# With one score piece, VectorE finishes the block in front before it takes up the new scores

## What was changed

In a step whose new block has one score piece, three engines get another order; the instructions are the same. On VectorE `ep_bs` and `ep_d` go in front of `score_out` and `row_max`, then `ep_e` and `ep_c` follow, and `p_lo` comes last. On ScalarE `stat_3` and `finish` (which is `stat_4` and `scale`) go in front of `probabilities`. On SyncE `transpose_q` is issued before `transpose_p`, as in all other steps. The branches for `K == 0` go: the loop ends at i = NCH - 2, where K is never 0. Nothing moves on TensorE and GpSimd.

```diff
--- before.py
+++ after.py
@@ -653,15 +653,10 @@
                     load_x(s + 1, 6)
                     transpose(s + 1, 5)
                     load_x(s + 1, 7)
-                if n_pieces(i + 1) > 1:
-                    if i:
-                        transpose_q(s, i - 1)
+                if i:
+                    transpose_q(s, i - 1)
+                if i + 1 < NCH:
                     transpose_p(s, i + 1)
-                else:
-                    if i + 1 < NCH:
-                        transpose_p(s, i + 1)
-                    if i:
-                        transpose_q(s, i - 1)
                 if nxt and i == NCH:
                     for e in range(H_UP, EC):
                         load_ring(item["KG", s + 1, 0, 0, e])
@@ -1125,16 +1120,13 @@
                 K = n_pieces(i + 1)
                 if 0 <= i - 1 < NCH:
                     stat_1(s, i - 1)
-                if K == 1:
-                    probabilities(s, i + 1)
-                if K == 0 and i - 1 < NCH:
+                if K == 1 and 0 <= i - 1:
                     stat_3(s, i - 1)
                 if 0 <= i - 2 < NCH:
                     finish(s, i - 2)
-                if K and 0 <= i - 1 < NCH:
+                if K > 1 and 0 <= i - 1:
                     stat_3(s, i - 1)
-                if K > 1:
-                    probabilities(s, i + 1)
+                probabilities(s, i + 1)
                 if nxt and i in (NCH - 4, NCH - 3):
                     norm(s + 1, 2 * (i - NCH + 4))
                     norm(s + 1, 2 * (i - NCH + 4) + 1)
@@ -1443,22 +1435,21 @@
                 if e1:
                     ep_a(s, i - 1)
                     ep_b(s, i - 1)
-                if K == 1:
-
-                    score_out(s, i + 1, 0)
-                    row_max(s, i + 1)
-                if K == 0 and e1:
-
+                if K == 1 and e1:
                     ep_bs(s, i - 1)
-                    ep_c(s, i - 1)
                 if e2:
                     ep_d(s, i - 2)
                 if K == 1:
-                    p_lo(s, i + 1)
-                if K and e1:
+                    score_out(s, i + 1, 0)
+                    row_max(s, i + 1)
+                if K > 1 and e1:
                     ep_bs(s, i - 1)
                 if e2:
                     ep_e(s, i - 2)
+                if K == 1:
+                    if e1:
+                        ep_c(s, i - 1)
+                    p_lo(s, i + 1)
                 if K > 1:
 
                     score_out(s, i + 1, 0)
@@ -1472,8 +1463,6 @@
                     p_lo(s, i + 1)
                     if nxt and i in (NCH - 4, NCH - 3):
                         norm_a(s + 1, 1 + 2 * (i - NCH + 4))
-                elif K and e1:
-                    ep_c(s, i - 1)
             if nxt:
                 ep_a(s, NCH - 2)
                 norm_a(s + 1, 5)
```

More of the change, by code:

```diff
@@ L1445, in dve @@
                     ep_b(s, i - 1)
+                if K == 1 and e1:
+                    ep_bs(s, i - 1)
+                if e2:
+                    ep_d(s, i - 2)
                 if K == 1:
@@ L1449, in dve @@
                     row_max(s, i + 1)
-                if K == 0 and e1:
-                    ep_bs(s, i - 1)
-                    ep_c(s, i - 1)
-                if e2:
-                    ep_d(s, i - 2)
-                if K == 1:
-                    p_lo(s, i + 1)
-                if K and e1:
+                if K > 1 and e1:
                     ep_bs(s, i - 1)
```

## The program it belongs to

```python
def layer(x):                                    # x: 16 sequences of 2048 rows of 1024
    h = layernorm(x)
    q, k, v = h @ WQ.T, h @ WK.T, h @ WV.T
    scores = (q @ k.T) / 32                      # causal: a row sees itself and earlier rows
    x = x + layernorm(softmax(scores) @ v)
    h = rms_norm(layernorm(x))
    scale = 127 / clip(max(abs(h)), 1e-5)        # one scale for each row
    hq = round(h * scale) / scale
    return x + layernorm(hq @ (w_int8 * weight_scale).T + bias)
```

## Where the time went without the edit

| | us |
|---|---|
| median of 3 runs (1580.06 to 1682.64) | 1580.2 |
| the profiled execution, its own time | 1582.54 |
| its span on the slowest core (core 3); all cores 1568.7 to 1581.5 | 1581.5 |
| PE busy | 1534.2 (97%) |
| DVE busy | 824.5 (52%) |
| ACT busy | 437.6 (28%) |
| POOL busy | 349.4 (22%) |

### Its profile

The page is one execution under the profiler, slowest core; times in us unless marked ns, Lnnn a source line. Parts: engine busy times, 40 slices in busy tenths (PEclk is TensorE's granted clock), DMA queues, the critical chain, the costliest instruction groups (busy, mean ns, idle before and its releaser), DMA issues.

```text
span 1581.5 us, 21786 instructions; the slowest of 8 cores (1568.7 to 1581.5 us)
## 1 busy us (share of the span) xinstructions
PE 1534.2 (97%) x7360; PEld 712.0 (45%) x7360; DVE 824.5 (52%) x1602; ACT 437.6 (28%) x814; POOL 349.4 (22%) x285
## 2 busy tenths in 40 slices
PE   7999999999999999999999999999999999999994
PEld 3444444444444444445444444444444454444441
DVE  4646544221334666566785754221325566656566
ACT  4543453222211122212433354222211221122121
POOL 0315820520110101011331850340020011101021
PEclk9999999999999999999999999999999999999997
DMA  8988896112343434335897589312152534435341
GB/s 234 239 229 254 242 241 211 54 66 89 115 121 61 102 91 105 87 89 131 184 245 185 175 205 239 102 54 93 63 166 52 123 72 96 108 85 106 79 106 53
DMA packets 226557, 211.66 MB, mean 134 GB/s; under 512 B 176528, under 2 KB 176528, under 8 KB 226448
## 3 DMA queue, kind: packets, MB, share of 16 engines
q1 hardware_dynamic: 198112, 133.19, 35.6%
q10 hardware_dynamic: 19264, 44.05, 8.8%
q0 software_dynamic: 9072, 33.03, 6.8%
HBM read 122.16 MB, written 45.09 MB: 106 GB/s over the span
## 4 chain that ended last, share of the span: by engine, by line
PE 79%; DVE 8%; DMA 5%; issue 4%; ACT 3%; SPq 1%; DVEq 0%; ACTq 0%
PE ps L861 7%; PE ps L859 7%; PE ps L860 7%; PE ps L840 6%; PE ps L842 6%; PE ps L844 6%; PE ps L818 6%; PE ps L819 6%; PE ps L820 6%; PE ps L894 6%; PE ps L880 5%; PE ps L882 5%; PE ps L881 5%; DMA qt<-qn 2%; SPq L500 1%
## 5 line engine op out<-in xcount | busy, mean ns | idle before, releaser
L859 PE MATMUL ps<-kg,qb 128*128 128x512 bf16 (+3 forms) x640 | 219.2, 347 | 0.0
L860 PE MATMUL ps<-kg,qb 128*128 128x512 bf16 (+3 forms) x640 | 219.2, 347 | 0.0
L861 PE MATMUL ps<-kg,qb 128*128 128x512 bf16 (+3 forms) x640 | 218.9, 347 | 0.0
L765 POOL TENSOR_TENSOR yy<-xc,yy 128x1024 f32<-128x1024 f32 x31 | 72.8, 2349 | 654.3 <-ACT yy L1071 654.3
L881 PE MATMUL ps<-v,pt 128*128 128x512 bf16 x544 | 206.2, 379 | 0.0
L882 PE MATMUL ps<-v,pt 128*128 128x512 bf16 x544 | 206.2, 379 | 0.0
L880 PE MATMUL ps<-v,pt 128*128 128x512 bf16 x544 | 206.2, 379 | 0.0
L894 PE MATMUL ps<-wfb,qt 128*128 128x512 bf16 x512 | 121.8, 393 | 23.8 <-DMA qt<-qn 22.8
L950 ACT ACTIVATE stc<-stc,c 128x1 f32<-128x1 f32 x96 | 28.2, 294 | 384.7 <-DVE stc L1322 206.2
L1218 DVE TENSOR_TENSOR kg<-ps,kg 128x512 bf16<-128x512 f32 x64 | 43.9, 688 | 144.1 <-ACT kg L1000 143.9
L1049 ACT ACTIVATE row<-row,stc 128x1024 f32<-128x1024 f32 (+7 forms) x48 | 43.1, 899 | 246.9 <-DVE stc L1300 246.9
(11 more groups left out here) (181 smaller groups left out, 2741.0 us busy)
## 6 DMA issues: line engine op xcount, KB each, us to landing
ring<-wv_s ACTq DMA_DIRECT2D x56, 512.0 KB, 4.5
qb<-q_s SPq DMA_DIRECT2D x32, 512.0 KB, 4.3
xc<-x POOLq DMA_DIRECT2D x31, 512.0 KB, 4.9
out<-yy POOLq DMA_DIRECT2D x31, 512.0 KB, 5.6
ring<-h_s ACTq DMA_DIRECT2D x28, 512.0 KB, 3.9
xin<-x SPq DMA_DIRECT2D x24, 512.0 KB, 5.0
wv_s<-vso SPq DMA_DIRECT2D x4, 1792.0 KB, 11.0
q_s<-ko SPq DMA_DIRECT2D x12, 512.0 KB, 5.0
```

The lines of the kernel that those rows point to most:

```text
L859: T.matmul(ps[:, 0:w], qh, kh, start=(j == 0), stop=False)
L860: T.matmul(ps[:, 0:w], qh, kl, start=False, stop=False)
L861: t = T.matmul(ps[:, 0:w], ql, kh, start=False, stop=(j == EC - 1 and k + 1 < len(ws)))
```

## Expected

TensorE, busy 1534.2 of 1581.5 us, was taken to bound the kernel. Step 9's 4.60 + 4.50 less step 5's 0.2 gave 8.9 us off 1582.5, 1573.6, and 2.3 lower as median: 1571.3, range 1567 to 1579.

## Measured

New time over old: 0.9952, so close to no change.

The changed kernel takes 1572.13 us (median of 5 runs, 1570.21 to 1573.87), against 1580.2 before. The ratio is 0.9952 with a 95% interval of 0.994 to 0.9964: 0.5% faster, clear of the scatter, and within the 2% that count as the same. The forecast was 1571.3. The 1580.2 is the median of five executions, two of which (1682.64 and 1884.91) fell in a slower state of the chip and are left out of the ratio. Timed once more beside the last experiments, the ratio was 0.9957 (0.9943 to 0.9972).

A forecast was written before the change was run, and what follows sets the result against it.

The forecast's parts named there:

- What bounds it, and the path: TensorE bounds, busy 1534.2 of 1581.5 us; VectorE's 3.47 us wait for block 10's scores delays `qt` for `dense(8)`.
- Step 9, idle time: TensorE's whole idle time before `dense(8)` goes: 2.91 us in the first sequence, 2.81 in the second.
- The order of the pieces: On VectorE in step 9, the new order starts `ep_e` 3.94 us earlier.
- the margin: In step 9, `dense(8)` could start at 681.1, 1.05 us before TensorE is ready at 682.17.
- Step 9, the clock: The 16 matmuls of `dense(8)` return from 5.30 to 3.61 us at full clock: 1.69 us gained in each sequence.
- rival C: In step 9 only the idle time comes back, the clock stays lowered: 5.5 us gained, 1574.7 us; chance 0.12.
- Steps 1, 3 and 5: Step 5 loses 0.1 us, twice; step 3 gains nothing; step 1's `dense(0)` is not among the waits.
- What moved behind cost nothing: `p_lo`, its transpose and the exponentials, put later, cost 0; step 9 leaves 18 us of cover before `attend(10)`.
- a sign of being wrong: A new wait for `pt` in front of `attend` (L880) would show the prediction wrong.
- B: The stall moves on to `dense(9)` in step 10, idling 2.3 us, twice 4.6 in all: 1576 us; chance 0.18.
- Another sign: `dense(9)` or `dense(4)` waiting by more than a microsecond would show the prediction wrong.
- D: The `pt` transpose, close behind, delays `qt` by up to 4.1 us at `dense(8)`, `dense(4)`, `dense(2)`: 1602.8 us; chance 0.08.

The follow-up runs named there:

- Step 9 alone: The new order in step 9 only, the rest as the kernel before: ratio 0.9947 to the kernel before, 1571.03 against 1578.62 us.
- the other three steps: The new order in steps 1, 3 and 5 only, step 9 as in the kernel before: ratio 0.9997 to the kernel before.
- the second profile: The unmodified changed kernel, timed and profiled again as yardstick beside the last experiments: ratio 0.9957 to the kernel before.
- the run with the wait filled: The kernel before, plus 13 useless TensorE matmuls ahead of its wait for `qt` of block 8: ratio 0.9991 to the kernel before.
- The experiment with three steps: The changed kernel with `ep_bs` and `ep_c` directly behind `ep_b` in steps 5, 13 and 14: ratio 1.0021 to the kernel before.

## Afterwards

### Why the prediction was right, and where it was not

*What bounds it, and the path.* Right. The two stalls of step 9 were the gain, and the wait of 3.47 us for the scores was their cause. Step 9 alone gives 0.9947; the other three steps give 0.9997.

*Step 9, idle time.* 2.91 and 2.81 forecast on core 3, 2.82 and 2.73 measured as median over the cores. The order of the pieces came out to 0.03 us (3.91 against 3.94), the landing at 5.8 against 5.7, the margin at 0.9 against 1.05.

*Step 9, the clock: mis-sized.* I took 1.69 twice, from core 3. It is there once in full (7 of 8 cores), and in the second sequence on 2 of 8 cores only. Cores 3 and 7 paid it in both sequences, so the profile I read was of one of the two cores with the most to win. By medians the term is 1.69 + 0. And some of it comes back later, which the forecast put at nothing: the idle time of 2 us at `dense(12)` of the first sequence, which cost no clock before, cost it on 5 of 8 cores in one profile and 2 of 8 in the other. Where it did, the first sequence took 360.3 to 360.9 us, where it did not 358.1 to 359.1. That is about 2.2 and not 1.69: part of the slow block's 1.69 is won back, as the wait in front of `dense(13)`, 0.7 to 1.2 us on the other cores, is gone on these; but then `dense(15)` waits for `yy`, 2.2 to 2.7 us where the other cores have 0.9 to 1.2. I had written that no `dense` with a shorter idle time ran slow. That holds for the rows of core 3 alone: in the same profile `dense(8)` of the first sequence ran slow after 2.37 us on core 5, and at full clock after 2.42 on core 4. I gave the clock a chance of failing only as rival C, in the same place. It happened in another.

*Steps 1, 3 and 5.* Forecast 0.1 lost, twice, in step 5; measured 0.20 and 0.05 in the second profile, 0.31 and -0.02 in the first. Step 3 nothing, as forecast (distance 28.11 before and after).

*What moved behind cost nothing.* Right: no core waits for `pt` in the first profile of the changed kernel. In the second, one core of eight waits 0.32 us in front of `attend(15)`, and one core waits 0.34 there in the run with the wait filled, whose order is the old one. So this wait, which the prediction had named as a sign of being wrong, is not the change's. The experiment with three steps shows the bill where the cover is short.

*The rivals and the signs of being wrong.* B did not come: in the first profile `dense(9)` starts without a wait in 15 of 16 cases (8 cores, 2 sequences), and after 0.30 us in one. Another sign that it had named did come, on one core: `dense(4)` of the first sequence waits 1.08 us on core 5 in the first profile (0.82 before), and nowhere else over 0.81. D did not come: with the transpose of `pt` close behind, `qt` landed in 5.8 us.

*The sum.* 8.9 us forecast, 8.07 by the medians of the runs, 7.6 and 6.8 by the two ratios. The medians over the cores give 4.16 + 2.82 = 7.0 in the second profile, and 2.19 + 3.02 = 5.2 in the first, where `dense(12)` ran slow on five cores. Too much in the forecast is the second clock term, 1.7; missing in it is what `dense(12)` and `dense(15)` give back. That the time came within 0.8 us of 1571.3 is therefore in part luck. How much of the second clock term the slowest core still pays, in a time that is always the slowest core's, no run shows. The profiled cores differ by 8.8, which looks like the forecast, but it isn't: core 1 after began its first `dense` 1.4 us earlier than core 3 before, which is scatter of the first phase, and `dense(12)` and `dense(15)` gave some back.

### What to carry to other kernels

An engine that waits for an instruction of low urgency, with urgent work queued behind it, has a stall that no busy share shows: look for the idle time in front of the instruction that stands ahead of the late chain, and ask which of the two is wanted first. Before an instruction is put off, measure its cover step by step: what was free with 18 us of cover cost 6.6 us of wait in step 14, part of it by transfers of GpSimd that moved along, and 12 bank waits where pieces outnumber banks. Ask too what comes behind the late chain: with the wait of `dense(12)` gone, that of `dense(13)` took its place, as its chain had not moved. And price a stall that also costs clock on all cores, not on the slowest one, since the slowest may be one of those where it cost most.

### What the runs showed of the hardware that I had not expected

Whether an idle time of 2 to 3 us costs TensorE its clock is not settled by its length. In the kernel before, `dense(8)` of the second sequence ran at full clock after idle times of 2.88 and 2.87 us (cores 0 and 1) and slow after 2.65 and 2.64 (cores 3 and 7). In the changed kernel `dense(12)` ran slow after 1.97 on core 2 and at full clock after 2.37 on core 5. Over all the profiles, the shortest idle time of a `dense` with a slow block behind it was 1.96 us and the longest without one 2.88. So a stall of that size costs up to 1.7 us or nothing. The price also seems to move: in the profiles in which step 13 has the order of before, `dense(12)` of the first sequence ran slow on none of the 15 cores whose `dense(8)` had run slow, and on 14 of the 49 others. No run shows why.
